# Edge records of row numbers and raw angles; angles and signs made for gathered records only

## The diff under test

The records keep the two row numbers and the raw angle. ScalarE writes them with three copies (`edge_numbers`) and one biased copy for the event count (`edge_counts`). `rec_d` and its write are gone; pairs are gathered from `erec_d`. GpSimd's passes over 125x800 that made angles, differences and ordered rows are gone, as are ScalarE's Relu, Sign, Abs and two Sin over 125x800 and VectorE's `pair_factors`. Gathered events get their reduction on GpSimd over 128x33. Gathered pairs get order, sign and reduction in `fields` over 128x3, in 15 dependent levels where there were 6, with a meeting with ScalarE (`pair_angles`) in between. `mark_pairs` gets one more pass on VectorE.

```diff
             clamped(h_theta, h_theta)
-            pool.wait_ge(S["edges"], 96)
-            link(TSp(erec[:, :, 1], i_raw, 1.0, 0.0, ALU.mult, ALU.add))
-            link(TSp(erec[:, :, 2], j_raw, 1.0, 0.0, ALU.mult, ALU.add))
-            whole_turns(turn, theta)
-            less_part(turn, theta, part_turn, TURN_HI)
+            pool.sem_inc(S["edge_pool"], 1)
             pool.wait_ge(S["edge_dve"], TOTALLED)
...
-            link(TSp(erec[:, :, 0], incl, sums4[0:EP, 0:1], 1.0, ALU.add, ALU.mult))
             link(TSp(hrec[:, :, 0], h_incl, sums4[0:HP, 1:2], 1.0, ALU.add, ALU.mult))
-            pool.sem_inc(S["edge_pool"], 1)
-            less_part(turn, theta, part_turn, TURN_MID)
-            less_part(turn, theta, part_turn, TURN_LO)
-            clamped(theta, erec[:, :, 3])
-            pool.sem_inc(S["edge_pool"], 1)
-            link(TTp(d_f, erec[:, :, 1], erec[:, :, 2], ALU.subtract))
-            pool.sem_inc(S["edge_pool"], 1)
-            pool.wait_ge(S["sines"], 1)
-            link(TTp(rec[:, :, 0], erec[:, :, 1], up, ALU.subtract))
-            link(TTp(rec[:, :, 1], erec[:, :, 2], up, ALU.add))
             pool.sem_inc(S["edge_pool"], 1)
...
-                level(1, TTp(dj, r_hi, r_lo, ALU.subtract))
-                level(2, TSp(v1, dj, odd[:, :], None, ALU.mult))
...
+                TSp(turns, r_theta, 1.0 / (2 * PI), MAGIC, ALU.mult, ALU.add)
+                level(1, TTp(order, r_i, r_j, ALU.subtract))
...
+                level(ANGLES, TSp(r_theta, r_theta, 3.1415925, -3.1415925, ALU.min, ALU.max))
...
+                pool.wait_ge(S["angles_done"], k * 2 + 2)
+                settle(pool)
+                TTp(alike, alike, sn, ALU.mult)
+                level(13, TTp(co0, tilt, sn, ALU.mult))
+                level(14, TTp(a_f, alike, cn, ALU.add))
+                TTp(a_cs, a_f, v1, ALU.mult)
+                level(15, TTp(a_co, co0, v1, ALU.mult))
                 pool.sem_inc(S["flds_ready"], 1)
...
-            pool.wait_ge(S["sines"], 9)
-            link(TTp(rec[:, :, 3], d_f, sine, ALU.mult))
+            pool.wait_ge(S["edge_dve"], PICKED)
+            e_theta, e_turns, e_part = words_r[:, :, 3], cos_of[:, HC:NCH], sin_of[:, HC:NCH]
+            whole_turns(e_turns, e_theta)
+            for part in (TURN_HI, TURN_MID, TURN_LO):
+                less_part(e_turns, e_theta, e_part, part)
+            clamped(e_theta, e_theta)
             pool.sem_inc(S["edge_pool"], 1)
...
+            def edge_numbers():
+
+                act.wait_ge(S["edges"], 96)
+                for w, v in ((1, i_raw), (2, j_raw), (3, theta)):
+                    nc.scalar.activation(erec[:, :, w], v, ACT.Copy).then_inc(S["sines"], 1)
+
+            def edge_counts():
+
+                act.wait_ge(S["edge_dve"], TOTALLED)
+                nc.scalar.activation(erec[:, :, 0], incl, ACT.Identity, bias=sums4[0:EP, 0:1]).then_inc(S["sines"], 1)
+
+            def pair_angles(k):
+
+                act.wait_ge(S["flds_own"], k * PERF + ANGLES)
+                nc.scalar.activation(cn, recs[:, :, 3], ACT.Abs).then_inc(S["angles_done"], 1)
+                nc.scalar.activation(sn, recs[:, :, 3], ACT.Sin)
+                act.wait_ge(S["angles_done"], k * 2 + 1)
+                nc.scalar.activation(cn, cn, ACT.Sin, bias=small[:, 13:14], scale=-1.0).then_inc(S["angles_done"], 1)
...
             start_step(1)
+            edge_numbers()
             end_step(1)
             start_step(2)
+            edge_counts()
             deviations(4)
...
             end_step(3)
-            act.wait_ge(S["edge_pool"], DIFFERED)
-            nc.scalar.activation(up, d_f, ACT.Relu).then_inc(S["sines"], 1)
-            act.wait_ge(S["sines"], 1)
-            nc.scalar.activation(d_f, d_f, ACT.Sign).then_inc(S["sines"], 1)
             start_step(4)
-            act.wait_ge(S["edge_pool"], ANGLES)
-            act.wait_ge(S["edge_dve"], SUMMED)
-            nc.scalar.activation(cosine, erec[:, :, 3], ACT.Abs).then_inc(S["sines"], 1)
+            act.wait_ge(S["edge_pool"], HEAD_ANGLES)
             nc.scalar.activation(h_cos, h_theta, ACT.Abs).then_inc(S["sines"], 1)
             nc.scalar.activation(h_sin, h_theta, ACT.Sin).then_inc(S["sines"], 1)
...
-            nc.scalar.activation(sine, erec[:, :, 3], ACT.Sin).then_inc(S["sines"], 1)
-            nc.scalar.activation(cosine, cosine, ACT.Sin, bias=small[0:EP, 13:14], scale=-1.0).then_inc(S["sines"], 2)
...
                 if not by_vector(c):
                     onehot_rows(c, c + 1 - c // 4)
+                if c == 24:
+                    pair_angles(0)
+            pair_angles(1)
...
                 better(k, 5)
+                pair_angles(k + 2)
...
             def mark_pairs():
 
-                dve.wait_ge(S["edge_pool"], CLAMPED)
-                el(TT(differ, rec[:, :, 1], rec[:, :, 0], ALU.not_equal))
-                el(STT(both_f, rec[:, :, 1], D - 0.5, differ, ALU.is_lt, ALU.mult))
+                dve.wait_ge(S["sines"], 2)
+                TT(hi_f, erec[:, :, 1], erec[:, :, 2], ALU.max)
+                el(TT(differ, erec[:, :, 1], erec[:, :, 2], ALU.not_equal))
+                el(STT(both_f, hi_f, D - 0.5, differ, ALU.is_lt, ALU.mult))
```

More of the change, by code:

```diff
@@ L96, in gnn_layer @@
         ends_d = dram("ends_d", [EP, NB // EP])
-        rec_d = dram("rec_d", [NE + 2 * P, REC])
-        erec_d = dram("erec_d", [NE + BK, REC])
+        erec_d = dram("erec_d", [NE + 2 * P, REC])
         hrec_d = dram("hrec_d", [HP * HL + BK, HREC])
@@ L136, in gnn_layer @@
         i_raw, j_raw = inclc.bitcast(I32), d_f.bitcast(I32)
-        part_turn, turn = differ, both_f
-        sine, cosine, up = in_i, in_j, theta
-        rec = prep(EL, REC, parts=EP)
+        hi_f, marked = in_i, in_j
         erec = prep(EL, REC, parts=EP)
@@ L163, in gnn_layer @@
         recs = chunk(G, REC)
-        fld = chunk(24, G)
+        fld = chunk(28, G)
         ahead_fld = chunk(6, G)
@@ L385, in gnn_layer @@
                   "blk_seen rows_in pos_seen recs_in found_own flds_own flds_ready taken Ot_ready scaled_rows TB_psum marks_ready Lready B_ready GT_psum GT_done Rt_ready ST_ready Y_ready D_psum D_done "
-                  "incl_out ends_out rec_out rstd_ready ngroups combT_ok comb_pe comb_dve setup_own wrg_ok x2_psum x2_done "
+                  "incl_out ends_out angles_done rstd_ready ngroups combT_ok comb_pe comb_dve setup_own wrg_ok x2_psum x2_done "
                   "std_need squared std_done scl_ready z_ready msk_ready rank_psum slot_ready "
@@ L424, in bcast_row @@
             return ap.rearrange("(a n) -> a n", a=1).broadcast_to([P, n])
-        tgt, oth, cs, co, cz, single, csb, cob, lastw, v0, v1, v2, dj, oth0, single0, co0 = [fld[:, i, :] for i in range(16)]
+        tgt, oth, cs, co, cz, single, csb, cob, lastw, v0, v1, v2, dj, oth0, single0, co0, order, lead, lo, hi, turns, part_turn, sn, cn, alike, tilt, a_f = [fld[:, i, :] for i in range(27)]
         a_tgt, a_oth, a_cs, a_co, a_cz, a_single = [ahead_fld[:, i, :] for i in range(6)]
@@ L430, in gnn_layer @@
         c_t, c_o, c_cs, c_co, c_last, c_cz = [cur[:, i, :] for i in range(6)]
-        RANGED, SUMMED, HEAD_SUMMED, TOTALLED, SPLIT, LOW_A, LOW_B, HIGH, HIST_READ, BLOCKS, PAIRED, PAIRS_READ, HEADED, FACTORS, PICKED, PLACED, GAM_IN, SCANNED, CARRIED, RESCALED, SCALED = range(1, 22)
-        HEAD_IN, ENDS, HEADS, ANGLES, DIFFERED, CLAMPED, NUMBERS_OUT, PAIR_RECORDS = range(1, 9)
+        RANGED, SUMMED, HEAD_SUMMED, TOTALLED, SPLIT, LOW_A, LOW_B, HIGH, HIST_READ, BLOCKS, PAIRED, PAIRS_READ, HEADED, PICKED, PLACED, GAM_IN, SCANNED, CARRIED, RESCALED, SCALED = range(1, 21)
+        HEAD_IN, HEAD_ANGLES, ENDS, HEADS, NUMBERS_OUT, REST_ANGLES = range(1, 7)
         HIST, BASES, PAIR_SUMS, TURNED, ROW, BACK, TURNED_BACK, OVERS, U_A, U_B, SWAPPED = range(1, 12)
         ROWS_OF, FULL_ROWS, HISTORY, SCALES, FLUSHED = range(1, 6)
-        PERF = 6
+        PERF, ANGLES = 15, 9
         LATE_COL = 3584
@@ L549, in _ @@
             sp.wait_ge(S["tables"], 1)
-            sp.dma_start(rec_d[NE:NE + 2 * P, :].rearrange("(p l) r -> p (l r)", l=2), padrec[:, :]).then_inc(S["rec_out"], 16)
-            sp.dma_start(erec_d[NE:NE + BK, :].rearrange("(o l) r -> o (l r)", o=1), zrow[0:1, 0:BK * REC]).then_inc(S["erec_out"], 16)
+            sp.dma_start(erec_d[NE:NE + 2 * P, :].rearrange("(p l) r -> p (l r)", l=2), padrec[:, :]).then_inc(S["erec_out"], 16)
             sp.dma_start(hrec_d[HP * HL:HP * HL + BK, :].rearrange("(o l) r -> o (l r)", o=1), zrow[0:1, 0:BK * HREC]).then_inc(S["hrec_out"], 16)
-            sp.wait_ge(S["edge_pool"], ANGLES)
+            sp.wait_ge(S["sines"], 4)
             for into, out_of in zip(parts_of(erec_d[0:NE, :].rearrange("(p l) r -> p (l r)", p=EP)), parts_of(erec.rearrange("p l r -> p (l r)"))):
@@ L568, in _ @@
                 sp.dma_start(into, out_of).then_inc(S["incl_out"], 16)
[L569 to L573, removed]
             sp.wait_ge(S["incl_out"], 48)
@@ L692, in _ @@
```

(70 more changed lines are left out.)

## What the kernel has to compute

```python
def step(mat, t):
    i, j, theta = t
    c = jnp.cos(theta)
    s = jnp.sin(theta)
    ri = mat[i]
    rj = mat[j]
    mat = mat.at[i].set(c * ri - s * rj)
    mat = mat.at[j].set(s * ri + c * rj)
    return (mat, None)
mat0 = jnp.eye(ndim, dtype=rots.dtype)
mat, _ = jax.lax.scan(step, mat0, (idx_i, idx_j, rots))
...
xn = _layernorm(x, axis=-1)
x = x + _L0_gnn_ref(xn, edge_weight, src, dst) + _L0_mix_ref(xn[None], ...)[0]
x = x + _L0_ffn_ref(_layernorm(x, axis=-1)[None], ...)[0]
```

## The kernel as it stood

| | before |
|---|---|
| median of 3 executions | 759.97 us (754.88 to 760.59) |
| profiled execution, time / span | 756.14 us / 754.3 us |
| PE busy | 646.4 us (86%) |
| DVE busy | 500.2 us (66%) |
| ACT busy | 442.5 us (59%) |
| POOL busy | 407.1 us (54%) |
| granted TensorE clock, mean | 0.932 of full speed |
| chain that ended last | PE 59%, DVE 22%, issue 7%, DMA 5%, ACT 3%, POOL 2% |

### Profiler output for the unedited kernel

The page is one execution under the profiler, slowest core; times in us unless marked ns, Lnnn a source line. Parts: engine busy times, 40 slices in busy tenths (PEclk is TensorE's granted clock), DMA queues, the critical chain, the costliest instruction groups (busy, mean ns, idle before and its releaser), DMA issues.

```text
span 754.3 us, 18066 instructions
## 1 busy us (share of the span) xinstructions
PE 646.4 (86%) x4083; PEld 550.6 (73%) x4084; DVE 500.2 (66%) x1870; ACT 442.5 (59%) x1218; POOL 407.1 (54%) x494
## 2 busy tenths in 40 slices
PE   6579799854488998609999999999979999999996
PEld 4356567632376765408998999899969999999996
DVE  5899658679867588834454444444446777777775
ACT  6447676567223287826665666566646666666663
POOL 7773778136230257751776676532336666666655
PEclk8879899975599999958999999999999999999999
DMA  7902112426610156642453334322223333333332
GB/s 199 259 9 78 24 33 26 122 77 216 187 36 1 57 161 199 204 159 67 134 153 117 120 120 129 96 68 64 67 70 92 104 104 109 99 95 105 105 92 66
DMA packets 60747, 79.70 MB, mean 106 GB/s; under 512 B 15719, under 2 KB 49381, under 8 KB 60319
## 3 DMA queue, kind: packets, MB, share of 16 engines
q1 hardware_dynamic: 45145, 43.27, 20.4%
q0 software_dynamic: 14976, 35.38, 14.3%
q10 hardware_dynamic: 576, 0.54, 0.2%
HBM read 47.53 MB, written 33.13 MB: 107 GB/s over the span
## 4 chain that ended last, share of the span: by engine, by line
PE 59%; DVE 22%; issue 7%; DMA 5%; ACT 3%; POOL 2%; SPq 1%; DVEq 1%; POOLq 0%; ACTq 0%
PE banks L2591 21%; PE banks L2601 20%; PE banks L2217 4%; PE banks L2196 3%; PE banks L2582 3%; PE banks L2543 2%; DVE R L1985 2%; DMA R<-send_d 2%; DVE R L1727 1%; DMA first_d<-R,dest_now 1%; DVE R L1405 1%; DVE topi L2011 1%; DVE R L1742 1%; DVE R L1300 1%; DMA R<-in_x_dram 1%
## 5 line engine op out<-in xcount | busy, mean ns | idle before, releaser
L2591 PE MATMUL banks<-R 128*128 128x128 f32 x1696 | 209.7, 277 | 2.3 <-ACT R L1249 2.3
L2591 PEld LDWEIGHTS banks<-R 128*128 128x128 f32 x1696 | 200.5, 194 | 3.1 <-ACT R L1249 3.1
L2601 PE MATMUL banks<-R 128*128 x848 | 200.4, 379 | 0.0
L1262 ACT ACTIVATE R<-banks,b1c 128x128 f32<-128x128 f32 x424 | 142.8, 364 | 52.4 <-PE banks L2591 52.2
L2601 PEld LDWEIGHTS banks<-R 128*128 128x128 f32 x848 | 153.1, 190 | 16.4
L1249 ACT ACTIVATE R<-banks,bet_c,gam_c 128x128 f32<-128x128 f32 x212 | 85.4, 453 | 106.1 <-PE banks L2582 103.8
L2104 DVE COPY R<-R 128x1024 f32 x106 | 74.5, 703 | 77.3 <-PE banks L2591 59.3
L897 POOL DMA_INDIRECT send_d<-R,slot_all x98 | 98.0, 1000 | 48.5 <-issue 40.1
L910 POOL DMA_INDIRECT first_d<-R,dest_now x54 | 60.2, 1116 | 92.3 <-DVE R L2109 80.0
L919 POOL DMA_INDIRECT R<-first_d,get_now x52 | 53.6, 1031 | 50.9 <-DVE get_now L2086 46.7
L910 POOL DMA_INDIRECT out_dram<-R,dest_now x52 | 64.4, 1238 | 30.2 <-issue 27.0
(11 more groups left out here) (542 smaller groups left out, 981.3 us busy)
## 6 DMA issues: line engine op xcount, KB each, us to landing
R<-send_d SPq DMA_DIRECT2D x106, 131.0 KB
R<-in_L_ffn_W_dram SPq DMA_DIRECT2D x16, 512.0 KB, 4.7
R<-in_x_dram SPq DMA_DIRECT2D x14, 512.0 KB, 4.2
R<-in_x_dram SPq DMA_DIRECT2D x5, 1024.0 KB, 11.1
send_d<-zrow SPq DMA_DIRECT2D x14, 131.0 KB, 2.6
send_d<-R,slot_all POOLq DMA_INDIRECT x98
erec_d<-R SPq DMA_DIRECT2D x1, 1400.0 KB
rec_d<-R SPq DMA_DIRECT2D x1, 1400.0 KB
```

The costliest lines, as they stand in the source:

```text
L1262: last = nc.scalar.activation(hT[b][:, c, :], bank[2 + 2 * b + c // 2][:, (c % 2) * P:(c % 2 + 1) * P], ACT.Gelu, bias=b1c[:, bass.ds(e, 1 ...
L2591: last = mm(bank[2 + 2 * b + c // 2][:, (c % 2) * P:(c % 2 + 1) * P], w1c[b][:, kb, c * P:(c + 1) * P], xmT[b][:, kb * P:(kb + 1) * P], st ...
L2601: last = mm(bank[6 + b][:, 0:D], hT[b][:, c, :], w2s[:, bass.ds(e, 1), c, :].rearrange("p a h -> p (a h)"), start=(c == 0), stop=(c == H / ...
```

## Forecast, written ahead of the run

The chain of waits was taken to run over VectorE, then ScalarE, from about 21 to 66 us, and TensorE from 80 us. Savings of 5.9 + 1.5 + 4 = 11.4 us gave 748.6 us; predicted 748.5 us, range 741 to 757.

## Measured

| | before | after |
|---|---|---|
| median | 757.57 us (754.88 to 760.59, 4 runs) | 748.46 us (746.09 to 749.27, 4 runs) |
| profiled execution, span | 754.3 us | 746.2 us |
| POOL busy | 407.1 us | 394.1 us |
| DVE busy | 500.2 us | 485.6 us |
| ACT busy | 442.5 us | 444.0 us |

The account below looks back on a forecast made before the run.

Parts of the forecast that it names:

- the first term: VectorE, 27 to 36 us: six small operations slowed beside GpSimd's passes over 125x800 lose 5.9 us, all on the chain.
- the second: VectorE, 44 to 57 us: another 5 us lost the same way, counted as 1.5 us because TensorE's work nearly fills the step.
- the third: ScalarE, 67 to 78 us: five passes over 125x800 leave, 6.0 us; about 4 us come through, VectorE's edge work ending at 85.2 us.
- ScalarE's new copies: About 1.7 us each, where ScalarE idled 10 us before the next exponentials; the fourth meets a slack of about 1 us.
- The longer rounds of `fields` fit: First round grows from 5.1 to about 10 us with the meeting; VectorE took its result 7 us after its end.
- The rival: Each of three longer `fields` rounds delays VectorE or ScalarE's one-hot rows 5 us, gains vanish: 770 us; slower by over 1%, 0.07.
- The gathers and the second table's write: Gathers start earlier, when the blocks are numbered; the second table's write no longer competes with the counts'; no size given.

## Afterwards

### Why the prediction was right, point by point

The forecast was 748.5 us, 11.4 us less than the 759.97 us then known, and faster by over 1%. Measured were 748.46 us after 757.57 us, 9.1 us less, ratio 0.9867 (0.9832 to 0.9902). The direction and the size hold; that the time agrees to 0.1 us is luck, since the known starting point was 2.4 us too high and the forecast gain 2.3 us too large.

The main cause is that GpSimd no longer works on VectorE's path between 27 and 36 us: with GpSimd's six passes over 125x800 put back there alone the kernel took 755.32 us, 6.9 us more. The second cause is ScalarE's shorter chain between 67 and 78 us: with its five passes over 125x800 put back alone it took 751.63 us, 3.2 us more by the medians and 5.1 by the ratios. The two account for 10 to 12 us of the 9.1 measured, which is as close as runs of this spread allow.

How the terms arise is best read from an execution in which the input landed nearly as early as in the one before, and sums 1 and 2 ran as slowly. (A sum is TensorE's 16 matmuls for a group of 512 nodes.) The changed kernel with only GpSimd's memsets moved, at 176 us, gives one (748.42 us in the median):

```profile
34.00 5.15 PE L2228 MATMUL banks<-R 128*128 128x256 f32 x16 [3.06 <-DVE R L1363]
...
47.09 5.41 PE L2228 MATMUL banks<-R 128*128 128x256 f32 x16 [2.75 <-ACT R L1017]
```

| start, us | before | memsets moved | difference |
|---|---|---|---|
| chain for the head edges | 26.58 | 26.75 | +0.2 |
| sum 1 | 39.79 | 34.00 | -5.8 |
| sum 2 | 53.09 | 47.09 | -6.0 |
| sum 3 | 65.01 | 58.90 | -6.1 |
| sum 4 | 79.79 | 69.25 | -10.5 |
| sum 5 | 91.38 | 80.54 | -10.8 |
| sum 6 | 101.35 | 92.20 | -9.2 |

So the first term gave 5.8 us, the second 0.3, the third 4.4, and 1.7 us were lost behind sum 5. TensorE's clock is no rival for the first term: sums 1 and 2 ran slowly on both sides.

**GpSimd holds up VectorE (5.9 us predicted).** Right. The chain of small operations for the head edges took 9.0 us before and 3.1 after, so it lost 5.9 us. With the passes back, each VectorE operation that began just behind one ended with it (0.90 us beside 0.86, 1.92 beside 1.87, alone 0.24). The Trainium skill, in the page "SBUF — State Buffer", section "Who interferes with whom", says that a VectorE instruction with two SBUF inputs contends with a GpSimd instruction that reads SBUF, and that the loser blocks until the other's end. The traces agree with it, with these numbers.

**The same losses between 44 and 57 us (1.5 us predicted).** The reading of the kernel before holds, but nearly nothing came of it. There sum 2 waited for VectorE, which ended 1.45 us behind ScalarE, and so 1.5 us could be won. In the changed kernel sum 2 waits 2.73 us for ScalarE, whose new fourth copy (1.73 us) stands in front. From the end of sum 1 to the start of sum 2 it took 7.8 us before and 7.9 us after. With these passes put back behind the first six, the kernel took 755.34 us against 755.32, for the same reason: sum 2 waited 2.77 us for ScalarE. The forecast had counted this gain and the fourth copy's cost apart, though both fall on the same step.

**ScalarE's five passes (4 us predicted of 6.0).** Right in size, but not in the reason. The forecast took all 6.0 us to lie on the chain, and 2 us of them to be hidden by VectorE's edge work. The first two passes ran from 67.58 to 69.35 us, while ScalarE's next step needed TensorE's sum 3, which ended only at 68.7 us, so at most 0.6 us of their 1.8 lay on the chain. Sum 4, which waited 5.28 us for ScalarE before and 0.85 us after, comes 14.78 and 10.35 us behind sum 3: 4.4 us. It also took 5.99 us before and takes 3.72 us now, so 2.3 us more could be won behind it. This part VectorE's marking and counting passes took: they end at 79.06 us in the changed kernel, TensorE waits 1.50 us for them, and sum 5 behind them takes 5.38 us and not 3.70. With these passes moved out of the way the kernel took 744.33 us, 4.1 us less, and in the timelines ScalarE's five passes then cost 6.0 us from sum 3 to sum 6, not 2.5. In the kernel before the same move brought nothing (ratio 0.9988, 0.9961 to 1.0015). So the change exposed a block that had been free.

**ScalarE's new copies fall where it idles, and the fourth meets a slack of 1 us.** The first three, yes: they took 4.52 us in a gap of 10 us. The fourth was a missed cost: 1.73 us in front of the exponentials that TensorE needs, more than the slack, and with it 2.73 us of waiting on TensorE. Moved one place back, the kernel took 744.96 us, 3.5 us less by the medians: 1.6 us lie in this wait and 1.7 us in a later sum, which took 3.69 us and not 5.38, for which no cause is shown.

**The longer rounds of `fields` fit (10 us predicted for the first, 11.3 measured).** Right, but with little to spare: VectorE took the first result 1.2 us after its end, where 7.5 us lay between before. With eight of a round's operations left out the kernel took 749.21 us, no less, though the meeting with ScalarE then kept the first round at 10.6 us. The rival, that the rounds hold something up by 5 us each, did not come about.

**The gathers and the second table's write.** GpSimd's first gather starts at 65.2 us and not at 74.5, earlier as forecast. The forecast also said that the second table's write competed with the counts' write. Put back, it changed nothing (748.14 us).

**What was not foreseen.** Sum 5 waited for VectorE and then ran at the lower clock (5.38 us for 3.70), 1.7 us. Between the last sum and the pair stage 1.8 us went: 0.9 us where GpSimd's memsets, now later against VectorE's work, met it (one pass 0.88 us instead of 0.32), the rest about where 14 idle matmuls took 5.45 us and not 3.37. These losses and the missing 1.2 us of the second term make 4.7 us, more than the 2.3 us by which the gain fell short. ScalarE's term gave 0.4 us more than predicted; the remainder is not accounted for, and the executions spread as widely (746.09 to 749.27 us after, 754.88 to 760.59 us before).

### What to carry to other kernels

Work that an engine does off the path can lengthen the path through another engine: look for one form of a small operation that has two durations in a trace (0.24 and 1.37 us here) and see what the neighbour does meanwhile. When a chain on one engine is shortened, ask at the same step what the second-longest chain is; here VectorE's passes were free before the change and cost 4.1 us after it, and moving them into a wait was worth nearly half as much as the change. When one change both frees an engine and puts new work on another, add the two up at the step where they meet: here a copy of 1.73 us on ScalarE took away what VectorE had won. A kernel with VectorE's passes moved into that wait, the event count moved out of the way of the exponentials and the memsets earlier took 742.22 us, against 748.46 after the change and 757.57 before.

### What the runs showed of the hardware

The same 16-matmul sum took 3.6 to 3.7 us or 5.1 to 6.8 us, the latter in stretches of a mean granted clock under 1.00, and the same 14 idle matmuls 3.37 us (before) or 5.45 us (after). At sum 4 the two go with the wait ahead of it: 5.9 to 6.1 us in the four profiled kernels where TensorE had waited 4.6 to 5.3 us for ScalarE, and 3.7 us in the ten where it had waited 0.85 us. So a delay on TensorE costs more than its length: ScalarE's five passes cost 3.8 us of waiting and 2.2 us through the slower sum. The mean granted clock was 0.83 from 40 to 60 us in the kernel before and 1.00 in the kernel after:

```profile
40.00:60.00 20.00, 17.37 (x66) 12.79 (x67) 19.62 (x40) 11.61 (x25) 14.61 (x10) 0.83 0.19 64
```

```profile
40.00:60.00 20.00, 17.27 (x129) 12.39 (x128) 18.46 (x43) 15.77 (x31) 0.00 (x0) 1.00 0.31 81
```

(the view by stretches: us, then busy us and instructions of PE, PEld, DVE, ACT and POOL, granted clock, DMA share, GB/s; before and after.) In the 20 us ahead of this stretch TensorE was busy for 10.1 us before and for 15.9 us after. This is one execution of each. Three further profiled kernels that are equal to the changed one up to here (a second table written, memsets moved, `fields` shortened) had a clock of 0.91 in the same stretch and a sum 2 of 5.41 us, with total times of 748.14 to 749.21 us. What decides between the two at sums 1 and 2 is open.

With GpSimd's passes in the way the executions also spread more widely, from 748.55 to 757.18 us in 12 runs, where the changed kernel's four lay within 3.2 us. The moment at which the input lands moves VectorE's chain against GpSimd's passes. In a profiled execution of the kernel before with its marking passes moved, the third batch of row statistics began at 19.19 us and not at 15.62, and the chain for the head edges took 6.5 us (30.53 to 36.98) where it took 9.0. Whether this makes the spread was not tried.
